# Differential attention: norm and gate of the heads moved into the attention core, output product by features

### What is the reference?

```python
# q, k: 16 heads of 16; v: 8 heads of 32
dots = einsum('bhid,bhjd->bhij', q, k)
attn = softmax(dots, axis=-1)
lam = exp(sum(lq1 * lk1)) - exp(sum(lq2 * lk2)) + LAMBDA_INIT
attn = attn.reshape(b, 8, 2, n, n)
attn = attn[:, :, 0] - lam * attn[:, :, 1]
out = einsum('bhij,bhjd->bhid', attn, v)
out = (out - mean(out)) * rsqrt(var(out) + 1e-5) * ln_gamma + ln_beta   # per head, 32 features
out = out * (1.0 - LAMBDA_INIT)
out = out.transpose(0, 2, 1, 3).reshape(b, n, 256)
out = out * sigmoid(x @ Wg + bg)
return out @ Wout + bout
```

### What was edited?

The norm of each head and its gate are applied per stage. `combine` on VectorE goes on to the centring element, squares, their sum and the variance. Pool then raises it to the power -1/2 and applies four elementwise operations (deviation, gamma, beta, gate); for the last stage VectorE does those four itself. The gates (product and sigmoid) are computed in the head, into a buffer of their own. The step after the core is replaced: transposes, copies, one product with both halves of the 256 inner features on halves of the columns, bias on ScalarE, and a product with `fold` that adds the halves and turns back to tokens. In the head, the queries of group 0 are loaded before the second half of the first group's stores. In all three attentions that use the core, TensorE awaits group 0 by head and no longer all eight transfers at once.

```diff
-        group_0_in, stored = pool_sems[15], pool_sems[17]
+        heads_in, stored = pool_sems[22:26], pool_sems[26]
...
+                    finish = chain(pool, finished)
+                    for _, _, kind, s in turns:
+                        if kind == 0:
+                            split_maxima(s)
+                            pool.wait_ge(max_split, s + 1)
+                        elif normed_heads:
+                            pool.wait_ge(spread, s + 1)
+                            root, operands_of = normed_heads
+                            root(finish, s)
+                            if s < NS - 1:
+                                heads, rstd, *rows = operands_of(s)
+                                finish(nc.gpsimd.tensor_tensor(heads, heads, rstd, ALU.mult))
+                                finish(nc.gpsimd.tensor_tensor(heads, heads, rows[0], ALU.mult))
+                                finish(nc.gpsimd.tensor_tensor(heads, heads, rows[1], ALU.add))
+                                finish(nc.gpsimd.tensor_tensor(heads, heads, rows[2], ALU.mult))
...
-                    def landed(s):
+                    def landed(s, u):
                         g = stages[s][0]
-                        if g not in have:
+                        if g == 0 and (g, u) not in have:
+                            have.add((g, u))
+                            pe.wait_ge(heads_in[u], 32)
+                        elif g and g not in have:
                             have.add(g)
-                            pe.wait_ge(loaded[g % 2], 128 * (g // 2 + 1))
+                            pe.wait_ge(loaded[g % 2], 128 * (g // 2 + g % 2))
...
+                    if normed_heads:
+                        dve.wait_ge(finished, 5 * (NS - 1) + 1)
+                        heads, rstd, *rows = normed_heads[1](NS - 1)
+                        link(nc.vector.tensor_tensor(heads, heads, rstd, ALU.mult))
+                        link(nc.vector.tensor_tensor(heads, heads, rows[0], ALU.mult))
+                        link(nc.vector.tensor_tensor(heads, heads, rows[1], ALU.add))
+                        link(nc.vector.tensor_tensor(heads, heads, rows[2], ALU.mult))
...
+                    pe.wait_ge(rest, 12)
+                    for j in range(5):
+                        if j >= 3:
+                            pe.wait_ge(valued, j - 2)
+                        for t in range(2 * j, min(2 * j + 2, NT)):
+                            last = nc.tensor.matmul(PS[0:PT, (20 + j) % 8, 256 * (t % 2):256 * (t % 2) + 256], tile(xT, t), W["aWg"][:, :], start=True, stop=True)
+                        last.then_inc(product, 1)
...
+                    for j in range(5):
+                        t0, t1 = 2 * j, min(2 * j + 2, NT)
+                        act.wait_ge(product, 18 + j)
+                        bank = PS[0:PT, (20 + j) % 8, 0:256 * (t1 - t0)].rearrange("p (t n) -> p t n", n=256)
+                        nc.scalar.activation(own_gates[:, t0:t1, :], bank, ACT.Sigmoid).then_inc(gated, 1)
...
+                    sp.wait_ge(ready, 4)
+                    sp.wait_ge(first_stored, 96)
+                    load_queries(sp, buffers, scr_qa, 96)
                     for p in range(3):
                         for scr, slots, kind in both:
                             store_part(sp, scr, 64, 64, part(kind, p, 0)[64:128], slots[p], stored)
-                    sp.wait_ge(ready, 4)
-                    sp.wait_ge(first_stored, 96)
-                    load_queries(sp, buffers, scr_qa, 96)
...
+            def root(finish, s):
+                finish(nc.gpsimd.tensor_tensor(of_heads(2, s), of_heads(1, s), minus_half[:, 0:6], ALU.pow))
...
-                nc.vector.tensor_tensor(heads[:, :, :, 0:31], both[:, :, :, 0, 0:31], both[:, :, :, 1, 0:31], ALU.add)
...
+                link(nc.vector.tensor_tensor(heads[:, :, :, 0:31], both[:, :, :, 0, 0:31], both[:, :, :, 1, 0:31], ALU.add))
+                s = NC * g + c
+                square = sq[:, 6:9, :].rearrange("p t (i n) -> p t i n", i=2)
+                total = stat[:, 3, 0:6].rearrange("p (t i) -> p t i", i=2)
+                link(nc.vector.tensor_reduce(heads[:, :, :, 31:32], heads[:, :, :, 0:31], AX.X, ALU.add, negate=True))
+                link(nc.vector.tensor_tensor(square, heads, heads, ALU.mult))
+                link(nc.vector.tensor_reduce(total, square, AX.X, ALU.add))
+                nc.vector.tensor_scalar(of_heads(1, s), stat[:, 3, 0:6], 1.0 / 32, 1e-5, ALU.mult, ALU.add).then_inc(spread, 1)
...
-            to_features([att[:, :, 0:128], att[:, :, 128:256]], 128, [FA[:, 0, :], FA[:, 1, :]], pad=False)
-            token_products(64, lambda t: [(tile(FA[:, 0], t), aWout[:, 0, :]), (tile(FA[:, 1], t), aWout[:, 1, :]), (ones_row[:, :], aBout[:, :])], add_to_h)
...
+                    def turn_heads(c):
+                        for half in range(2):
+                            for t in range(3):
+                                last = nc.tensor.transpose(PS[:, 2 * c + half, PT * t:PT * t + PT], att[:, 3 * c + t, 128 * half:128 * half + 128], ident[0:PT, 0:PT])
+                            last.then_inc(turned, 1)
...
+                        for half in range(2):
+                            last = nc.tensor.matmul(PS[64 * half:64 * half + 64, 6 + c % 2, 0:CW], aWout[:, half, :], chunk(turned_heads[:, half, :], c),
+                                                    start=True, stop=True, skip_group_check=True)
...
+                            last = nc.tensor.matmul(PS[0:PT, c, D * t:D * t + D], tile(folded, 3 * c + t), fold[:, :], start=True, stop=True)
...
+                    for n in range(2 * NC):
+                        dve.wait_ge(turned, n + 1)
+                        nc.vector.tensor_copy(chunk(turned_heads[:, n % 2, :], n // 2), PS[:, n, 0:CW]).then_inc(copied, 1)
+                    for c in range(NC):
+                        add_out(c)
...
+                        nc.scalar.activation(chunk(folded, c), PS[:, 6 + c % 2, 0:CW], ACT.Identity, bias=out_bias[:, :]).then_inc(gathered, 1)
```

More of the change, by code:

```diff
@@ L36, in build @@
     stack = ExitStack()
-    pool_sems = [stack.enter_context(nc.semaphore(f"step_{n}")) for n in range(19)]
-    assert pool_sems[-1].num - pool_sems[0].num == 18
+    pool_sems = [stack.enter_context(nc.semaphore(f"step_{n}")) for n in range(27)]
+    assert pool_sems[-1].num - pool_sems[0].num == 26
     def sb(name, shape, dt=fp32):
@@ L44, in step @@
     @contextmanager
-    def step(*names):
+    def step(*names, ends_transfers=False):
         used = pool_sems[0:len(names)]
+        assert len(names) <= 22
         with nc.Block() as block:
             yield (block, *used)
-        nc.all_engine_barrier(sems_to_clear=range(used[0].num, used[-1].num + 1))
+        last = pool_sems[-1] if ends_transfers else used[-1]
+        nc.all_engine_barrier(sems_to_clear=range(used[0].num, last.num + 1))
     def chain(eng, sem):
@@ L98, in build @@
         aWout = sb("aWout", [128, 2, 64])
-        aBout = sb("aBout", [1, 64])
         lam_in = sb("lam_in", [PT, 4, 16])
@@ L148, in build @@
         x2 = of_late(4688, TP)
-        mod_b2, mod_br = of_late(8018, 1), of_late(8019, 1)
+        mod_b2, mod_br, out_bias = of_late(8018, 1), of_late(8019, 1), of_late(8020, 1)
+        own_gates = of_late(5714, 256 * NT)[0:PT].rearrange("p (t n) -> p t n", n=256)
         routing_rows = tmp[0:8 * NT, 0, 0:PT]
@@ L187, in build @@
                  (W["fv"][:, :], A["L3_ffn_wvT"]), (W["fo"][:, :], A["L3_ffn_woT"]), (W["router"][:, :], A["L3_ffn_routerT"]),
-                 (aWout[:, :, :], A["L0_attn_Wout"].rearrange("(g p) n -> p g n", p=128)), (aBout[:, :], A["L0_attn_bout"]),
+                 (aWout[:, :, :], A["L0_attn_Wout"].rearrange("(g p) n -> p g n", p=128)),
                  (ln_g[:, :], A["L0_attn_ln_gamma"].to_broadcast([PT, 32])),
@@ L487, in load_queries, with stacked_attention @@
                 q = by_chunk(buffers[u // 2][0])
-                eng.dma_start(q[0:K, :, u % 2, :], scr.rearrange("h r s n -> h (r s) n")[u]).then_inc(group_0_in, 16)
+                eng.dma_start(q[0:K, :, u % 2, :], scr.rearrange("h r s n -> h (r s) n")[u]).then_inc(heads_in[u], 16)
         def load_keys(eng, buffers, scr, K, shared):
             for u in range(4):
-                eng.dma_start(buffers[u // 2][1][0:K, u % 2, :], scr.rearrange("h r s n -> h (r s) n")[u // 2 if shared else u]).then_inc(group_0_in, 16)
+                eng.dma_start(buffers[u // 2][1][0:K, u % 2, :], scr.rearrange("h r s n -> h (r s) n")[u // 2 if shared else u]).then_inc(heads_in[u], 16)
         sums = FA[:, 0, 0:2 * CW].rearrange("p (a n) -> p a n", a=2)
-        def stacked_attention(nh, d, scr_q, scr_k, shared_keys, width, shared_values, causal, bias, keys_each, pair_buffers, ring_tiles, n_stores, combine):
+        def stacked_attention(nh, d, scr_q, scr_k, shared_keys, width, shared_values, causal, bias, keys_each, pair_buffers, ring_tiles, n_stores, combine, normed_heads=None):
             K = 6 * d
```

(91 more changed lines are left out.)

### Where does the old version spend its time?

One profiled execution on the slowest core, in us unless ns is written; L12 is line 12 of the kernel. 1 busy time (PEld: TensorE's weight loads), 2 busy tenths in 40 slices (PEclk: granted clock), 3 DMA queues, 4 the chain that ended last, 5 costly groups with the idle time before them and its releaser, 6 DMA issues. The chain is left out here.

```text
span 9159.7 us, 114852 instructions
## 1 busy us (share of the span) xinstructions
PE 6801.9 (74%) x38425; PEld 3549.3 (39%) x38425; DVE 4926.8 (54%) x11136; ACT 3482.2 (38%) x8147; POOL 851.6 (9%) x1257
## 2 busy tenths in 40 slices
PE   4796776868677776868669686696776868677776
PEld 2243433434334433434334343343433434334433
DVE  3574535645366544756348464474545645366544
ACT  1172423524244342534325251372423524244342
POOL 0000101010010101101010010100101010010101
PEclk9796777978688787878779686796777968688787
DMA  1200012000020001200021001200012001020001
GB/s 49 63 15 1 23 23 63 15 13 22 21 63 8 15 20 32 58 1 15 19 48 43 1 15 31 63 15 1 23 23 63 15 12 22 20 63 8 15 20 32
DMA packets 239765, 245.34 MB, mean 27 GB/s; under 512 B 75150, under 2 KB 184018, under 8 KB 238962
## 3 DMA queue, kind: packets, MB, share of 16 engines
q1 hardware_dynamic: 229906, 221.70, 10.6%
q10 hardware_dynamic: 9216, 15.77, 0.7%
HBM read 158.74 MB, written 77.24 MB: 26 GB/s over the span
## 5 line engine op out<-in xcount | busy, mean ns | idle before, releaser
L779 DVE TENSOR_REDUCE partmax<-PS 114x1 f32<-114x342 f32 x5760 | 2576.3, 504 | 693.3 <-PE PS L662 536.3
L751 ACT ACTIVATE P<-PS 114x342 f32<-114x342 f32 x4192 | 1612.5, 460 | 1645.8 <-PE PS L682 1220.8
L662 PE MATMUL PS<-k_pair,q_pair 96*114 96x342 bf16 (+1 forms) x1584 | 608.8, 430 | 387.1 <-PEq L50 192.3
L698 PE MATMUL PS<-P,vv 114*32 114x342 f32 x8384 | 818.3, 465 | 0.0
L751 ACT ACTIVATE gates<-PS 114x342 f32<-114x342 f32 x1424 | 547.1, 461 | 191.7 <-PE PS L682 163.4
L662 PE MATMUL PS<-FB 96*114 96x342 bf16 (+1 forms) x1584 | 533.9, 354 | 1.2
L662 PEld LDWEIGHTS PS<-k_pair,q_pair 96*114 96x114 bf16 (+1 forms) x1584 | 244.6, 156 | 711.9 <-DVE partmax L779 310.5
L877 PE MATMUL PS<-xT,gammaT 64*85 64x342 f32 (+1 forms) x1152 | 458.6, 513 | 55.1 <-POOL FB L937 49.5
L682 PE MATMUL PS<-q_pair,k_pair 99*114 99x342 bf16 (+1 forms) x1584 | 499.1, 325 | 0.0
L662 PE MATMUL PS<-tmp 96*114 96x342 bf16 (+1 forms) x1296 | 487.8, 417 | 14.4 <-DVE partmax L779 12.5
L682 PE MATMUL PS<-FB 99*114 99x342 bf16 (+1 forms) x1584 | 461.6, 323 | 8.1 <-ACT P L751 4.1
(11 more groups left out here) (431 smaller groups left out, 10678.7 us busy)
## 6 DMA issues: line engine op xcount, KB each, us to landing
P<-scr_w SPq DMA_DIRECT2D x384, 171.0 KB, 3.2
scr_qa<-parts SPq DMA_DIRECT2D x16, 384.8 KB, 4.6
scr_ka<-P SPq DMA_DIRECT2D x16, 384.8 KB, 5.8
scr_qa<-parts SPq DMA_DIRECT2D x24, 256.5 KB, 7.5
scr_ka<-P SPq DMA_DIRECT2D x24, 256.5 KB, 7.2
q_pair<-scr_qa SPq DMA_DIRECT2D x32, 192.4 KB, 4.2
tmp<-scr_qa SPq DMA_DIRECT2D x32, 192.4 KB, 4.4
scr_qa<-parts SPq DMA_DIRECT2D x8, 769.5 KB, 9.5
```

Source lines behind the costliest of these rows:

```text
L662: last = nc.tensor.matmul(o[:, 0:CW], q[0:rows_a, t // 3, PT * (t % 3):PT * (t % 3) + PT], chunk(k[0:rows_a], kc), start=True, stop=not (m ...
L698: last = nc.tensor.matmul(accumulator(s, u), vv[:, j, 32 * v:32 * v + 32], ring(m, u), start=(j == 0), stop=(j == n_keys(stages[s][1]) - 1))
L751: nc.scalar.activation(ring(m, u), PS[0:PT, n % 3, 0:CW], ACT.Exp).then_inc(raised, 1)
L779: nc.vector.tensor_reduce(part[:, s % 2, row_of(u), t % 3, kc:kc + 1], PS[0:PT, 3 + n % 3, 0:CW], AX.X, ALU.max).then_inc(taken, 1)
```

### How long did it take before?

| | |
|---|---|
| time, median of 3 executions | 9179.92 us (9173.72 to 9180.55) |
| the profiled execution's own time | 9161.32 us |
| its span | 9159.7 us |
| TensorE products busy | 6801.9 us (74%) |
| VectorE busy | 4926.8 us (54%) |
| ScalarE busy | 3482.2 us (38%) |
| Pool busy | 851.6 us (9%) |
| mean granted TensorE clock | 0.783 of full speed |

### What happened to the run time?

Slower: a run takes 2.8% more time than it did.

| | before | after |
|---|---|---|
| time, median | 9179.89 us (9173.72 to 9180.55, 4 runs) | 9438.08 us (9388.66 to 9463.55, 4 runs) |
| the profiled execution's own time | 9161.32 us | 9456.24 us |
| its span | 9159.7 us | 9454.3 us |
| TensorE products busy | 6801.9 us (74%) | 7126.4 us (75%) |
| VectorE busy | 4926.8 us (54%) | 4948.6 us (52%) |

The change made the kernel slower: ratio 1.0276, 95% interval 1.023 to 1.0323, 258 us by the medians. TensorE executed fewer products (38233 instead of 38425) and was busy for 325 us longer. That pair of numbers suggests the clock.

What follows compares the result with a forecast made beforehand. It took the kernel as bound by the serial part after the core and by the VectorE-TensorE lockstep inside it. 25 - 14 + 1 = 12 us, times eight about 96 us: from 9180 to 9084 us, 8 chances in 10 between 9015 and 9150.

Steps and rivals of the forecast that it cites:

- The serial part: Behind the differential core: emptying the serial norm, gate, transposes and output product saves about 25 us per batch element.
- Its two steps: Behind the core: transposes start near 696 instead of 712; the new output step takes 9 us instead of 18.2.
- The lengthening of the stages: Inside the core: no slack left, so 1.4 us more on VectorE lengthens ten of twelve stages, 14 us given back.
- The way named for ending slower: In the core: each longer combination costs 3 us, through empty TensorE time or lower clock; about 9210 us; slower 0.12.
- Pool has room: On Pool: it has room for the work moved there, with the power put at 1.8 us.
- Head, stores and finer waits: Gates in the head, reordered stores and finer waits: 1 us saved, net, per batch element.

### Why was the prediction wrong?

It forecast 9084 us, with a range from 9015 to 9150; the kernel took 9438.08.

**Main cause.** The change lets VectorE compute four statistics in one piece behind each stage's combination (where it divides the weighted sums and subtracts the paired heads), and meanwhile TensorE waits for VectorE to free a bank: 1.9 us in nine of the core's twelve stages, where it was 0.5 us. Around the end of such a wait TensorE's clock falls from 2.4 to 1.2 GHz (granted clock 1.00 to 0.50), 59 times in the eight elements and never there before the change, and it stays low for 123 to 133 us of an element's core in seven elements and 27 in one. From the first to the twelfth combination of an element this costs 47 us: 259.0 us on average, against 211.8 with the same statistics and TensorE kept at work. With twelve useless products put into each of these waits, and nothing else changed, the clock stayed at 1.00 there and the kernel took 9051.10 us, 387 less than the changed kernel; eight times 47 us is 378. With the four statistics alone added to the kernel before, the clock fell in the same way and the kernel took 9650.67 us, 483 more than without them.

The Trainium skill, page "TensorE: Matmul & The Clock Gate", section "A second HAM failure mode: psum-queue depth-cycling", describes a kernel whose TensorE idles shortly between groups of products, as it cycles through PSUM banks, often enough for the clock to swing between its two levels. The traces here agree: in the changed kernel the granted clock swings between 0.50 and 1.00, and the long stages take 21.5 to 32.1 us.

**The serial part: right.** The prediction put 25 us per element on moving norm, gate and output product out of the empty stretch behind the core. It measured 25.6 us (43.0 to 17.4 from the last combination to the next layer). Its two steps were nearly right too: the transposes started 16.2 us earlier for 16 predicted, and the output step took 10.1 us for 9.

**The lengthening of the stages: right only at full clock.** The prediction said that the added 1.4 us "should lengthen ten of twelve stages in full: 14 us given back". At full clock, with TensorE kept at work, it lengthened nine stages, from 177.5 us to 189.7, so 12.2 us. But in the changed kernel they took 228.9 us, and the two behind them 30.1 instead of 22.1: 59.4 us in place of 14.

**The step that failed** is this term of the sum, 14 us for the longer stages: it priced the hold by its length alone and took the clock as given. Before the change the granted clock was 1.00 from each element's first combination to its last, and over the first nine of these stages TensorE was idle for at most 0.5 us at a time; the change made that 1.9 us, and the term has nothing for a lower clock. The prediction named one only in its way of ending slower, at half the price.

**The way named for ending slower: right in kind, half in size.** It said that each longer combination might throw the lockstep off by 3 us, through empty TensorE time or a lower clock, for 9210 us. It was 5.9 us per stage (59.4 over ten), and ending slower had 12 chances in 100. The larger part was the clock: with TensorE kept at work over the same hold, 12.2 of the 59.4 us remained.

**Pool has room: right.** Pool's time in nine stages rose from 12 to 44 us, and it shows as no loss: with the statistics spread, one behind every fourth maximum, and Pool's norm behind the next splitting of the maxima, Pool did the same 44 us of work, the clock stayed at 1.00 and the kernel took 8992.57 us. The power on six columns took 1.33 us, not 1.8.

**Head, stores and finer waits: wrong in sign, small.** Put at 1 us saved, they cost 3.5 us in the head (the step that makes queries, keys and values) and 1.6 us from there up to the first combination, and the other layers took 2.4 us less: 2.7 us lost per element, 22 us in all. The 2.4 us may not be a saving, since four kernels with the same code in those layers differ by as much (746.5 to 749.4). The head ends with SyncE's last issue of a store, 0.93 us ahead of the first score product, while the sigmoids of the gates end 10 to 11 us before that issue does. With the old order of the stores put back into the kernel with spread statistics, the head was 2.3 us shorter, so the reordering, counted among the savings, cost 2.3 of the 3.5 us. The kernel's time did not show it (8988.83 against 8992.57 us): in the profiles the stretch from there to the first combination was 2.2 us longer, with more of it at the lower clock, and why is open.

### What carries over to other kernels?

When work goes onto an engine that another one waits for in a short ring of buffers, ask for its longest unbroken hold, not only for its sum: here the same 1.4 us per stage cost 59 us per element in one piece and under 3 us in four pieces. Where a wait on TensorE gets longer, price its clock from rows at both levels, not its idle time alone. A stretch at a lowered granted clock with ordinary busy shares is the sign to look for: in the changed kernel TensorE was busy for 28.12 of 30 us at a clock of 0.72 and for 20.12 of 22 us at 1.00, so a slowed engine does not look idle.

### What did the runs show of the hardware that was not expected?

Between the first and the twelfth combination TensorE's clock fell only around the end of idle stretches of 1.9 us (59 falls in the changed kernel) and 2.0 us (56 falls with the statistics alone added to the kernel before). It had no fall where these stretches were 0.5 us (before the change) or 0.6 us (statistics spread), or were filled with useless products. A fall came as early as 0.5 us before the engine was back at work and as late as 2.2 us after. Once low the clock can outlast its cause: at the end of seven of the eight cores of the changed kernel it stayed at 0.50 for 47.8 us, and in a stretch of 26 us of them TensorE shows no idle time. The start of the core is alike before the change too: 34 us at 0.50 with TensorE busy for 33.79. Why it did not rise there is open. The fall is not the same in every stage or element: of the changed kernel's elements seven took 230 to 234 us for the nine stages and one 201.3 us, and its runs spread over 75 us, those with TensorE kept at work over 22 us.
